# State-space scan: GpSimd's state first, B copied into PSUM in halves, softplus steps placed singly

**Trace summary.** How to read it: one execution, slowest core, us unless ns; L and a number is a source line. 1 busy time by engine, 2 the same in 40 slices (tenths; PEclk the granted TensorE clock), 3 DMA queues, 4 the chain that set the end, 5 groups by cost and what they waited for, 6 DMA issues and landing times.

```text
span 22967.4 us, 318013 instructions
## 1 busy us (share of the span) xinstructions
PE 20376.4 (89%) x97601; PEld 11618.6 (51%) x97601; DVE 19709.6 (86%) x25881; ACT 13584.2 (59%) x20743; POOL 13074.6 (57%) x4861
## 2 busy tenths in 40 slices
PE   4989998999999999888888888888888888888888
PEld 3777777777777777533333333333333333333333
DVE  4767676767676767899999999999999999999999
ACT  2434343434343434477777777777777777777776
POOL 0000000000000000499999999999999999999998
PEclk7999999999999999999999999999999999999999
DMA  3131414141414131444444444444444444444444
GB/s 98 64 117 63 119 61 120 61 121 60 122 59 123 57 117 48 157 167 167 193 167 167 192 168 167 193 167 167 194 167 167 194 167 167 193 167 167 189 167 165
DMA packets 1136131, 3206.91 MB, mean 140 GB/s; under 512 B 345769, under 2 KB 617530, under 8 KB 850106
## 3 DMA queue, kind: packets, MB, share of 16 engines
q1 hardware_dynamic: 1135546, 3199.60, 37.8%
HBM read 2900.83 MB, written 298.46 MB: 139 GB/s over the span
## 4 chain that ended last, share of the span: by engine, by line
PE 36%; DVE 9%; issue 7%; ACT 4%; DMA 2%; DVEq 0%; ACTq 0%; SPq 0%; POOL 0%; POOLq 0%
PE yp L2303 18%; PE pj L2259 9%; DVE hid L2526 5%; DVE hid L2532 3%; PE pj L2288 2%; PE pj L2318 2%; PE pj L2276 2%; PE pj L2267 2%; PE yp L2295 2%; ACT t L2385 1%; DVE delta L2568 1%; DMA bc<-bc_rows 1%; ACT xn L2399 1%; ACT du L2433 1%; ACT du L2441 1%
## 5 line engine op out<-in xcount | busy, mean ns | idle before, releaser
L2634 POOL TENSOR_TENSOR hid<-hid,bc 128x2048 f32<-128x2048 f32 x2048 | 7809.2, 3813 | 924.5 <-DVE carry L2540 921.6
L2303 PE MATMUL yp<-hid,ident 128*128 128x512 f32 x16384 | 7353.9, 598 | 435.9 <-POOL hid L2634 435.9
L1986 POOL TENSOR_TENSOR work<-xpad 128x1320 f32 (+1 forms) x248 | 740.5, 2986 | 8658.6 <-DVE work L1028 4927.8
L2303 PEld LDWEIGHTS yp<-hid,ident 128*128 128x128 f32 x16384 | 3042.8, 189 | 4640.7 <-issue 3962.0
L2526 DVE TENSOR_TENSOR_SCAN hid<-da,carry,t 128x512 f32<-128x512 f32 x3968 | 4858.0, 1266 | 110.9 <-DVE carry L2540 7.6
L2532 DVE TENSOR_TENSOR_SCAN hid<-t,carry,hid 128x512 f32<-128x512 f32 x3968 | 4829.0, 1259 | 31.2 <-ACT t L2374 29.9
L2627 POOL TENSOR_TENSOR hid<-bc,du 128x1024 f32<-128x1024 f32 x2048 | 4094.2, 1999 | 195.5 <-PE yp L2303 169.4
L1748 ACT ACTIVATE work<-bk 128x256 f32<-128x256 f32 (+2 forms) x3696 | 1624.0, 482 | 4348.2 <-PE bk L1367 4105.0
L2374 ACT ACTIVATE t<-delta,v_a 128x512 f32<-128x512 f32 x4096 | 2659.4, 681 | 1572.7 <-DVE hid L2532 1569.7
L2259 PE MATMUL pj<-xn,w_x 128*128 128x512 f32 x4096 | 2374.7, 734 | 1071.9 <-ACT xn L2399 1023.9
L2385 ACT ACTIVATE t<-bc 128x1024 f32<-128x1024 f32 x2048 | 2097.1, 1024 | 1446.5 <-DVE hid L2526 1396.2
(11 more groups left out here) (314 smaller groups left out, 21573.1 us busy)
## 6 DMA issues: line engine op xcount, KB each, us to landing
bc<-bc_rows SPq DMA_DIRECT2D x1024, 2048.0 KB, 7.1
work<-in_shift_d SPq DMA_DIRECT2D x256, 512.0 KB, 4.5
work<-in_x SPq DMA_DIRECT2D x256, 256.0 KB, 2.9
work<-in_x SPq DMA_DIRECT2D x128, 512.0 KB, 5.2
xpad<-in_x SPq DMA_DIRECT2D x32, 2048.0 KB, 12.3
gated<-work SPq DMA_DIRECT2D x256, 256.0 KB, 2.4
region<-gated SPq DMA_DIRECT2D x256, 256.0 KB, 2.7
region<-heads SPq DMA_DIRECT2D x1024, 64.0 KB, 2.3
```

Of the source, the lines that this page charges most:

```text
L2303: m = nc.tensor.matmul(yp[:, h, :], ident[:, :], hid[:, k % 4, n, :], start=False, stop=(g == G - 1 and n == 3), skip_group_check=True)
L2634: nc.gpsimd.tensor_tensor(hid[:, k % 4, :, :], hid[:, k % 4, :, :], bc[:, g, 1, :, :], ALU.mult).then_inc(s_hc.sem, 1)
```

**Starting point.**

- median of 3 runs: 22984.36 us (22983.6 to 22986.4)
- profiled execution, its own time: 22969.19 us
- its span: 22967.4 us
- granted TensorE clock, mean: 0.955 of full speed
- busy, whole span: PE / DVE / ACT / POOL: 89% / 86% / 59% / 57%
- busy in 12000 to 12800 us (layer 1): PE / DVE / ACT / POOL: 712.08 / 777.92 / 600.96 / 739.24 us
- one chunk of layer 1, from one start of `xn` (L2399) to the next: 16002.20 to 16054.08 us
- idle time of PE ahead of the input projection (L2259) in that chunk: 3.88 us

**Reference program.**

```python
xz = u @ W_in
xs, z = jnp.split(xz, 2, axis=-1)
# causal convolution of 4 taps over xs, then
xc = jax.nn.silu(xt.transpose(0, 2, 1))
dbl = xc @ W_xproj
dt, Bm, Cm = jnp.split(dbl, [DT_RANK, DT_RANK + D_STATE], axis=-1)
delta = jax.nn.softplus(dt @ W_dt + b_dt)
A = -jnp.exp(A_log)

def step(hs, inp):
    d_t, B_t, C_t, u_t = inp
    dA = jnp.exp(d_t[:, :, None] * A)
    h_new = dA * hs + (d_t * u_t)[:, :, None] * B_t[:, None, :]
    y_t = jnp.einsum('bdn,bn->bd', h_new, C_t)
    return (h_new, y_t)
...
y = ys.transpose(1, 0, 2) + xc * D_param
y = y * jax.nn.silu(z)
out = y @ W_out
```

**Patch.** VectorE scans state 2 of a block, one of those whose B times `du` comes from GpSimd, first, then states 0 and 1, then state 3, and each scan signals by itself. ScalarE copies B into `t0` and makes `t1` in halves, each behind the scan that frees its half. SiLU and the softplus steps (Abs, Relu, Exp, Ln) of the two halves are placed one at a time between the blocks. On VectorE the gate of half 1 moves from ahead of block 2's scans to behind them, and the sums that give `delta` move behind block 6, the second of them into block 7. GpSimd makes `du` of half 0 behind `weigh` of block 6, and that of half 1 behind the next chunk's first product. The load of the next chunk's B and C no longer waits for `s_t0`. TensorE's program is untouched. The diff leaves out the helpers of the front (`front_xc`, `front_relu`, `front_exp`, `front_log`, `front_delta`, `input_du`), which now take one half h as an argument instead of looping over both.

```diff
-        s_t0 = Counter(sem("s_b_in_psum"), BL)
+        s_t0 = Counter(sem("s_b_in_psum"), 2 * BL)
-        s_e1 = Counter(sem("s_decay_in_psum"), BL)
+        s_e1 = Counter(sem("s_decay_in_psum"), 2 * BL)
-        s_p0 = Counter(sem("s_first_pair_scanned"), BL)
-        s_scan = Counter(sem("s_scanned"), BL)
+        s_scan = Counter(sem("s_scanned"), 4 * BL)
...
                 for g in range(G):
 
                     sp.wait_ge(s_hc.sem, s_hc.at(f - 1, 2 * g + 2))
-                    sp.wait_ge(s_t0.sem, s_t0.at(f - 1, 2 * g + 2))
                     sp.dma_start(bc[:, g, :, :, :].rearrange("p s n t -> p s (n t)"), src[:, 4 * g * CH:4 * (g + 1) * CH].unsqueeze(0).broadcast_to([P, 2, 4 * CH])).then_inc(s_bc[g], 16)
 
             def start_image(b, before):
...
                     return
                 g, h = gh(k)
 
-                act.wait_ge(s_p0.sem, s_p0.at(c, k - 1))
+                act.wait_ge(s_scan.sem, s_scan.at(c, 4 * (k - 2) + 3))
                 if k < 2:
                     act.wait_ge(s_delta.sem, s_delta.at(c, h + 1))
                 for j in range(2):
                     m = nc.scalar.activation(da[:, k % 2, j, :], delta[:, q, h, :], ACT.Exp, scale=v_a[:, h, 4 * g + j:4 * g + j + 1])
                 m.then_inc(s_da.sem, 1)
 
-            def decay_psum(c, q, k):
+            def decay_psum(c, q, k, j):
                 if c is None:
                     return
                 g, h = gh(k)
 
-                act.wait_ge(s_scan.sem, s_scan.at(c, k))
+                act.wait_ge(s_scan.sem, s_scan.at(c, 4 * (k - 1) + (1, 4)[j]))
                 if k < 2:
                     act.wait_ge(s_delta.sem, s_delta.at(c, h + 1))
-                for j in range(2):
-                    m = nc.scalar.activation(t1[:, j, :], delta[:, q, h, :], ACT.Exp, scale=v_a[:, h, 4 * g + 2 + j:4 * g + 3 + j])
-                m.then_inc(s_e1.sem, 1)
-
-            def b_psum(c, k):
+                nc.scalar.activation(t1[:, j, :], delta[:, q, h, :], ACT.Exp, scale=v_a[:, h, 4 * g + 2 + j:4 * g + 3 + j]).then_inc(s_e1.sem, 1)
+
+            def b_psum(c, k, j):
                 if c is None:
                     return
                 g, h = gh(k)
 
-                act.wait_ge(s_p0.sem, s_p0.at(c, k))
+                act.wait_ge(s_scan.sem, s_scan.at(c, 4 * (k - 1) + 2 + j))
                 if h == 0:
                     act.wait_ge(s_bc[g], c * 16 + 16)
-                nc.scalar.activation(t0[:, :, :], bc[:, g, 0, 0:2, :], ACT.Copy).then_inc(s_t0.sem, 1)
+                nc.scalar.activation(t0[:, j, :], bc[:, g, 0, j, :], ACT.Copy).then_inc(s_t0.sem, 1)
 
...
             def body(s):
                 t, c, f, qf = s[:4]
                 q = 1 - qf
                 front_xn(s)
-                decay_psum(c, q, 0)
-                decay(c, q, 1)
-                b_psum(c, 1)
-                decay_psum(c, q, 1)
-                decay(c, q, 2)
-                b_psum(c, 2)
-                decay_psum(c, q, 2)
+                for k in range(2):
+                    decay_psum(c, q, k, 1)
+                    decay(c, q, k + 1)
+                    decay_psum(c, q, k + 1, 0)
+                    b_psum(c, k + 1, 0)
+                    b_psum(c, k + 1, 1)
+                decay_psum(c, q, 2, 1)
                 decay(c, q, 3)
-                front_xc(f, qf)
-                b_psum(c, 3)
+                decay_psum(c, q, 3, 0)
+                front_xc(f, qf, 0)
+                b_psum(c, 3, 0)
+                b_psum(c, 3, 1)
+                front_xc(f, qf, 1)
                 front_z(f, qf)
                 nc.scalar.preload_act_table_set("natural_log_exp_and_others")
-                decay_psum(c, q, 3)
+                decay_psum(c, q, 3, 1)
+                b_psum(c, 4, 0)
+                b_psum(c, 4, 1)
+                decay_psum(c, q, 4, 0)
                 decay(c, q, 4)
-                b_psum(c, 4)
                 front_rows(f)
-                decay_psum(c, q, 4)
+                decay_psum(c, q, 4, 1)
+                b_psum(c, 5, 0)
+                decay_psum(c, q, 5, 0)
+                b_psum(c, 5, 1)
                 decay(c, q, 5)
                 front_abs(f, qf, 0)
-                b_psum(c, 5)
-                decay_psum(c, q, 5)
+                front_relu(f, qf, 0)
+                decay_psum(c, q, 5, 1)
+                front_exp(f, qf, 0)
+                b_psum(c, 6, 0)
+                decay_psum(c, q, 6, 0)
+                b_psum(c, 6, 1)
                 decay(c, q, 6)
+                front_log(f, qf, 0)
                 front_abs(f, qf, 1)
-                front_exp(f, qf)
-                b_psum(c, 6)
-                front_log(f, qf)
-                decay_psum(c, q, 6)
+                decay_psum(c, q, 6, 1)
+                front_relu(f, qf, 1)
+                b_psum(c, 7, 0)
+                decay_psum(c, q, 7, 0)
+                b_psum(c, 7, 1)
                 decay(c, q, 7)
-                b_psum(c, 7)
-                decay_psum(c, q, 7)
+                front_exp(f, qf, 1)
+                front_log(f, qf, 1)
+                decay_psum(c, q, 7, 1)
                 decay(f, qf, 0)
-                b_psum(f, 0)
+                b_psum(f, 0, 0)
+                decay_psum(f, qf, 0, 0)
+                b_psum(f, 0, 1)
 
             nc.scalar.preload_act_table_set("natural_log_exp_and_others")
             chunks(act, body)
 
         @block.vector
         def _(dve):
-            credit(dve, s_delta, s_m, s_p0, s_scan, s_cout, s_yg, s_img)
+            credit(dve, s_delta, s_m, s_scan, s_cout, s_yg, s_img)
             nc.vector.memset(ident[:, :], 0.0).then_inc(s_cst, 1)
             nc.vector.memset(zeros[:, :], 0.0)
             dve.wait_ge(s_w, 16 * NW)
...
                 if c is None:
                     return
                 g, h = gh(k)
-                dve.wait_ge(s_t0.sem, s_t0.at(c, k + 1))
+                dve.wait_ge(s_t0.sem, s_t0.at(c, 2 * k + 2))
                 if g == 0:
                     dve.wait_ge(s_du.sem, s_du.at(c, h + 1))
                 nc.vector.tensor_tensor(t0[:, :, :], t0[:, :, :], du[:, q, h, :].unsqueeze(1).broadcast_to([P, 2, CH]), ALU.mult).then_inc(s_m.sem, 1)
 
-            def scan(c, k, fresh):
+            def scan(c, k, fresh, between=None):
                 if c is None:
+                    if between:
+                        between()
                     return
                 g, h = gh(k)
-                dve.wait_ge(s_m.sem, s_m.at(c, k + 1))
-                dve.wait_ge(s_da.sem, s_da.at(c, k + 1))
-
                 dve.wait_ge(s_ysum.sem, s_ysum.at(c, k - 3))
+                dve.wait_ge(s_mp.sem, s_mp.at(c, k + 1))
                 if not fresh:
                     dve.wait_ge(s_cout.sem, s_cout.at(c, k - BL + 1))
                 first = lambda j: 0.0 if fresh else carry[:, h, 4 * g + j:4 * g + j + 1]
+
+                def pool_state(j):
+                    dve.wait_ge(s_e1.sem, s_e1.at(c, 2 * k + j - 1))
+                    o = hid[:, k % 4, j, :]
+                    nc.vector.tensor_tensor_scan(o, t1[:, j - 2, :], o, first(j), ALU.mult, ALU.add).then_inc(s_scan.sem, 1)
+
+                pool_state(2)
+                dve.wait_ge(s_m.sem, s_m.at(c, k + 1))
+                dve.wait_ge(s_da.sem, s_da.at(c, k + 1))
                 for j in range(2):
-                    m = nc.vector.tensor_tensor_scan(hid[:, k % 4, j, :], da[:, k % 2, j, :], t0[:, j, :], first(j), ALU.mult, ALU.add)
-                m.then_inc(s_p0.sem, 1)
-                dve.wait_ge(s_e1.sem, s_e1.at(c, k + 1))
-                dve.wait_ge(s_mp.sem, s_mp.at(c, k + 1))
-                for j in range(2, 4):
-                    o = hid[:, k % 4, j, :]
-                    m = nc.vector.tensor_tensor_scan(o, t1[:, j - 2, :], o, first(j), ALU.mult, ALU.add)
-                m.then_inc(s_scan.sem, 1)
+                    nc.vector.tensor_tensor_scan(hid[:, k % 4, j, :], da[:, k % 2, j, :], t0[:, j, :], first(j), ALU.mult, ALU.add).then_inc(s_scan.sem, 1)
+                if between:
+                    between()
+                pool_state(3)
 
             def carry_out(c, k):
                 if c is None:
                     return
                 g, h = gh(k)
-                dve.wait_ge(s_scan.sem, s_scan.at(c, k + 1))
+                dve.wait_ge(s_scan.sem, s_scan.at(c, 4 * k + 4))
                 nc.vector.reduce_max(carry[:, h, 4 * g:4 * (g + 1)], hid[:, k % 4, :, CH - 1:CH], AX.X).then_inc(s_cout.sem, 1)
 
             def gate(t, q, h):
...
                 times_du(c, q, 2)
                 carry_out(c, 1)
                 gate(t, qf, 0)
-                gate(t, qf, 1)
                 scan(c, 2, s.fresh_core)
                 times_du(c, q, 3)
                 carry_out(c, 2)
+                gate(t, qf, 1)
                 scan(c, 3, s.fresh_core)
                 times_du(c, q, 4)
                 carry_out(c, 3)
...
                 scan(c, 5, s.fresh_core)
                 times_du(c, q, 6)
```

(44 more changed lines are left out.)

**Forecast.** VectorE, busy nearly all of a 51.88 us chunk, was taken as the bound; 2.1 + 1.6 + 1.9 + 0.4 less 1.0 and 0.3 gave 4.7 us a chunk, taken as 4.4, or 1120 us: 24100 us, range 23600 to 24450.

**After the run.** Change in run time: +6.4%.

The changed kernel takes 24444.88 us (median of 3 runs, 24441.6 to 24452.79) against 22984.36 us: 1460.5 us more, a ratio of 1.0637 (95% interval 1.0618 to 1.0656). The profiled execution has a span of 24451.0 us. Over 256 chunks that is 5.7 us a chunk; between two image boundaries a chunk went from 51.88 to 58.03 us.

What follows compares the result with a forecast made beforehand.

Steps and rivals of the forecast that it cites:

- The chain behind the gate: From the late gate's end through skip product, z and second decay: 5.7 us, covered by three VectorE scans of 3.6 us.
- the wait for that decay: VectorE at block 3's last scan: 2.1 us of wait a chunk, plus 1.6 us for the lower clock.
- The lower clock behind TensorE's idle time: TensorE, idle nearly 5 us, drops its granted clock: 1.6 us more a chunk for four slow products.
- The wait of the image addition: VectorE arrives 8.4 us behind the gate, the output projection ends at 10.3: 1.9 us of wait a chunk.
- The finer order: Splitting the copy and spreading the softplus steps removes most of the wait for B in PSUM, 1.0 us a chunk.
- the delayed copy of B: On ScalarE the first SiLU and its table load stand ahead of block 3's copy of B: 0.4 us a chunk.
- The 0.3 us a chunk taken off for the image wait that was there before: Subtracted from the loss at the image addition, as a wait already there before the change: 0.3 us a chunk.
- the wait for B: VectorE's wait for B in PSUM, 1.0 us a chunk; removing most of it gains about 256 us over 256 chunks.
- The sum: Net loss of 4.7 us a chunk, 3.1 without the clock drop; 4.4 us taken, or 1120 us.

**Why the prediction held, and where a step of it missed.**

The change made the kernel slower by 1460 us (22984 to 24445 us); 24100 was forecast, with a range up to 24450, so the time lies inside it by only 5 us, and one term of the sum was missing. The main cause is the gate of half 1, moved behind block 2's scans while TensorE's order stayed. Moved alone, in the kernel before, it costs 1442 us. TensorE may not compute the skip product of half 1 before that gate, since it overwrites what the gate reads, and behind that product stand, in fixed orders, both z projections, SiLU of z, a table load and the decay that block 3's last scan needs.

- **The chain behind the gate, forecast at 5.7 us at full clock with 3.6 us of scans to cover it.** Right: with the clock lowered the chain took 7.1 us where 7.3 were forecast, and the wait for that decay was 3.6 us a chunk where 2.1 and 1.6 for the clock, 3.7 in sum, were forecast. That it runs through TensorE and not through the gate's own cost is shown by the kernel with the gate left late and the skip product moved behind z: 23583 us, the same as with the gate put back.
- **The lower clock behind TensorE's idle time, forecast at 1.6 us.** Right. The granted clock was 0.56 behind 5.4 us of idle time; with the skip product of half 0 issued six times to fill that gap it stayed at 1.00, the wait fell from 3.56 to 2.04 us and the kernel took 24066 us, 1.5 us a chunk less.
- **The wait of the image addition, forecast at 1.9 us and put down to the gate.** The size was near (2.2 us): VectorE comes to the addition 8.0 us behind the gate at full clock, as the kernel with the gap filled shows, and not 8.4. The gate was not the only cause. With the gate alone put back the wait stayed: 193.3 us in 5000, against 189.0 with the gate late. The second cause is that GpSimd's state is scanned first: its decay for block 3 waits for a scan of block 2, and ScalarE holds the first SiLU and its table load behind it. With the gate put back and both SiLU steps ahead of that decay the image wait went, though the kernel took 24016 us, since VectorE then waited 389.1 us in 5000 for GpSimd. The 0.3 us a chunk taken off for the image wait that was there before stand in no row: before the change it was 13.5 us in 5000, 0.14 us a chunk.
- **The finer order taken as a gain of 1.0 us a chunk against 0.4 for the delayed copy of B.** This is the step that missed. The delayed copy itself cost less, 0.25 us in the chunk read, but with the gate put back the rest of the change still cost 600 us, 2.3 us a chunk, where a gain was forecast. Besides the image wait, VectorE waited 1.2 us a chunk for GpSimd's product, which it now wants 2.4 us (two scans) earlier in each block; the sum had no such term. With the gate and the order of the scans both put back the kernel took 22744 us, 240 us faster than before, near the 256 us that the wait for B was worth, with 0.6 us a chunk of image wait left.
- **The sum.** 4.7 us a chunk with the clock lowered was 1200 us, and I shaded it to 1120, for which no row gives a reason; measured were 5.7. The missing 1.2 us for GpSimd is about the difference.

The parts don't add: putting the gate back took 862 us away, the order of the scans then 839, yet the gate alone on the old order costs 1442. Both orders wait for the same late chain, 5.45 and 0.43 us at its two ends in the old order, 3.56 and 2.22 us in the new. What stays open is the order of the scans undone with the gate still late, which wasn't run. Two numbers stand on either side: the kernel before with the late gate took 24426 us, still with its wait for B (112.0 us in 5000), and 22744 with both put back plus the gate's 1442 is 24186, so my estimate is that it would bring between 20 and 260 us of the 1460.

The Trainium skill, "PSUM — Partial Sum Buffer", section "Engine vs sequencer instructions", states that the queues of ScalarE, VectorE and GpSimdE are strictly first in, first out, and that matmuls start and complete in program order. The trace of the changed kernel agrees for ScalarE: in one chunk the last decay of block 3 waits for nothing but block 2's last scan, which started at 16049.12 us and took 1.26, but it stood behind SiLU of z and a table load and started at 16058.88.

**What to carry to other kernels.**

Where several engines run fixed orders, moving a step on one of them is safe only if every other engine's order is looked at behind it: follow the moved step to the first instruction that waits for it, then everything behind that instruction, until the chain comes back to the bottleneck engine, and set its length against the work that covers it. Taking a helper's product first shortens that helper's slack by as much as was moved, here two scans of 1.2 us, and a helper that the bottleneck engine never waited for can then hold it up. When a reordering has several parts, time each alone and the rest without it: here one part was enough for the whole loss, another cost 839 us once the first was undone, and the remainder gained 1%.

**What the runs showed of the hardware.**

TensorE's granted clock fell behind short gaps too. In the kernel with the gate put back and both SiLU steps of ScalarE first it waited 2.14 us for the rows of B, C and the step size, after 7.2 us of work at 1.00, and the next 6.1 us were granted 0.52, the level of 1.2 GHz: products that took 7.15 us elsewhere took 9.73. In that chunk VectorE then waited 4.56 us for GpSimd, whose product stood behind the first of these sums; no run separates what the clock had in it. With the gate alone put back 2.42 us of waiting were followed by 0.55 over the next 3.65 us, while waits of 1.02 and 0.49 us in the chunk before left z at its usual speed. The scans themselves took the same within 1% in either order: 1271 ns the mean of one with PSUM decays and 1256 with the others, where 1259 and 1266 stood before.
